# First norm's tokens of groups 3 to 8 transposed on TensorE instead of by DMA, in a transformer layer on 8 cores

### What is the reference?

```python
def _L0_attn_ref(x, Wq, bq, Wk, bk, Wv, bv, Wo, bo):      # 16 heads of 64, causal
    q = (x @ Wq.T + bq).reshape(B, T, H, D).transpose(0, 2, 1, 3)
    ...
    attn = jnp.einsum('bhqd,bhkd->bhqk', q, k) / scale
    attn = jnp.where(causal, attn, -inf)
    attn = jax.nn.softmax(attn, axis=-1)
    out = jnp.einsum('bhqk,bhkd->bhqd', attn, v)
    return out.transpose(0, 2, 1, 3).reshape(B, T, H * D) @ Wo.T + bo

def _L0_ffn_ref(x, W1, b1, W2, b2):                        # d_ff = 4096
    # quantize: clip(round(W / (mean|W| + eps)), -1, 1)
    h = jax.nn.relu(x @ quantize(W1).T + b1)
    return h @ quantize(W2).T + b2

x = x + _layernorm(_L0_attn_ref(_layernorm(x), ...))
x = x + _layernorm(_L0_ffn_ref(_layernorm(x), ...))
```

### Which lines change?

All 32 tiles go the way of the first eight: `tr` becomes a TensorE job of eight 128x128 transposes into a PSUM bank, followed by a VectorE copy into `s_ln1T`. In the first stage that is eight more jobs in the ring of six banks (tiles 8 to 15); in the attention stage sixteen more jobs of the stream (tiles 16 to 31), each transpose counted as 0.3 of a matmul in the budget. The 24 transposing DMAs, their semaphores and SyncE's waits for them go. The outputs of attention (`s_oT`) and the tokens of the feed-forward (`s_ln3T`) are still transposed by DMA.

```diff
     def tr(t):
         if pending and pending[0] == t:
             apply1()
-        if t < 8:
-            qjob("tr", t)
-        else:
-            qs.append(("trd", t))
+        qjob("tr", t)
...
-    mms = {"v": DC, "k": DC, "q": DC, "gam": 1, "wo": DC, "ff1": DC, "ff2": FC}
+    mms = {"tr": DC, "v": DC, "k": DC, "q": DC, "gam": 1, "wo": DC, "ff1": DC, "ff2": FC}
...
             job = stream[0]
-            if job[0] == "tr":
-                steps.append(("trd", job[1]))
-                stream.pop(0)
-                continue
...
-            k = min(max(1, int(state["budget"] + 0.5)), mms[job[0]] - state["mm"])
+            c = 0.3 if job[0] == "tr" else 1.0
+            k = min(max(1, int(state["budget"] / c + 0.5)), mms[job[0]] - state["mm"])
...
-            state["budget"] -= k
+            state["budget"] -= k * c
...
-            def transpose_ln1(t):
-                g = t // 4
-                e.wait_ge(v_ln1, t + 1)
-                job = ("q", g - 2, 7)
-                e.wait_ge(*((t_q, q_no[job] + 1) if job in q_no else (t_f, f_no[job] + 1)))
-                e.dma_start_transpose(
-                    s_ln1T[g % 2][:].rearrange("p (c x) -> p c x", c=DC)[:, :, (t % 4) * 128:(t % 4 + 1) * 128],
-                    s_ln1[t % 4][:]).then_inc(m_trd[t % 4], 16)
...
                     _, g, tl, half = job
-                    if g < 2:
-                        result_wait(e, ("tr", 4 * g + tl))
-                    else:
-                        e.wait_ge(m_trd[tl], 16 * (g - 1))
+                    result_wait(e, ("tr", 4 * g + tl))
...
-                    if job[0] in ("v", "k", "q"):
+                    if job[0] in ("tr", "v", "k", "q"):
                         m = proj(job, bank, k0, k1)
...
-                if t >= 12:
-                    e.wait_ge(m_trd[t % 4], 16 * ((t - 8) // 4))
-                elif t >= 4:
-                    e.wait_ge(t_q, q_no[("tr", t - 4)] + 1)
+                if t >= 4:
+                    job = ("tr", t - 4)
+                    e.wait_ge(*((t_q, q_no[job] + 1) if job in q_no else (t_f, f_no[job] + 1)))
...
-                    if job[0] in ("v", "q"):
+                    if job[0] in ("tr", "v", "q"):
                         proj_out(job, bank, v_f)
```

More of the change, by code:

```diff
@@ L535, in build_program @@
         m_otr = [sem("m_otr0"), sem("m_otr1")]
-        m_trd = [sem(f"m_trd{i}") for i in range(4)]
         m_ln3 = [sem(f"m_ln3_{i}") for i in range(4)]
@@ L643, in store @@
                     e.dma_start(dst, s_stK[k % NST][:]).then_inc(m_stK[k % NST], 16)
-            def transpose_ln1(t):
-                g = t // 4
-                e.wait_ge(v_ln1, t + 1)
-                job = ("q", g - 2, 7)
-                e.wait_ge(*((t_q, q_no[job] + 1) if job in q_no else (t_f, f_no[job] + 1)))
-                e.dma_start_transpose(
-                    s_ln1T[g % 2][:].rearrange("p (c x) -> p c x", c=DC)[:, :, (t % 4) * 128:(t % 4 + 1) * 128],
-                    s_ln1[t % 4][:]).then_inc(m_trd[t % 4], 16)
             for s in steps_q:
-                if s[0] == "trd":
-                    transpose_ln1(s[1])
-                elif s[0] == "ldx1":
+                if s[0] == "ldx1":
                     load_x(s[1])
```

### What does the profiler show before the change?

One profiled execution on the slowest core, in us unless ns is written; L12 is line 12 of the kernel. 1 busy time (PEld: TensorE's weight loads), 2 busy tenths in 40 slices (PEclk: granted clock), 3 DMA queues, 4 the chain that ended last, 5 costly groups with the idle time before them and its releaser, 6 DMA issues.

```text
span 2118.0 us, 47780 instructions; the slowest of 8 cores (2102.9 to 2118.0 us)
## 1 busy us (share of the span) xinstructions
PE 2009.0 (95%) x17006; PEld 1014.3 (48%) x17006; DVE 956.5 (45%) x1636; ACT 1354.5 (64%) x1638; POOL 162.5 (8%) x292
## 2 busy tenths in 40 slices
PE   5998997999878979999999999999999999999997
PEld 2433453554434545555555555555555544444443
DVE  5454654545567774333533253234333440623403
ACT  3554885887756777777887788778877833122130
POOL 3100010011111110000000000000000000100000
PEclk9999999999989989999999999999999999999999
DMA  8998898996897675422742165225622440513302
GB/s 264 313 216 236 263 224 248 216 232 193 212 222 211 192 214 141 136 72 62 166 144 73 58 147 140 86 62 133 149 87 64 127 120 11 146 53 78 102 1 70
DMA packets 251699, 311.64 MB, mean 147 GB/s; under 512 B 140496, under 2 KB 173264, under 8 KB 251472
## 3 DMA queue, kind: packets, MB, share of 16 engines
q1 hardware_dynamic: 209616, 158.87, 32.0%
q0 software_dynamic: 41856, 149.71, 22.9%
HBM read 220.95 MB, written 67.37 MB: 136 GB/s over the span
## 4 chain that ended last, share of the span: by engine, by line
PE 83%; issue 4%; DMA 4%; ACT 3%; DVE 3%; SPq 2%; POOL 0%; ACTq 0%; DVEq 0%; POOLq 0%
PE pF L937 17%; PE pF L947 16%; PE pS L876 13%; PE pO L896 11%; PE pS L947 6%; PE pF L826 5%; PE pS L937 5%; PE pF L932 4%; PE pF L820 3%; ACT s_PT L1253 3%; PE pS L826 2%; SPq L652 2%; DMA s_kv<-KV 1%; PE pS L932 1%; DMA s_oT<-O 1%
## 5 line engine op out<-in xcount | busy, mean ns | idle before, releaser
L1253 ACT ACTIVATE s_PT<-pS,s_cneg 128x1024 bf16<-128x1024 f32 (+3 forms) x1152 | 1137.7, 1041 | 315.3 <-PE pS L876 312.6
L896 PEld LDWEIGHTS pO<-s_kv,s_PT 128*128 128x128 bf16 x8448 | 340.0, 98 | 147.7 <-issue 17.9
L876 PE MATMUL pS<-s_q,s_kv 64*128 64x512 bf16 (+3 forms) x2304 | 357.1, 369 | 34.9 <-ACT s_PT L1253 19.7
L937 PE MATMUL pF<-s_ln3T,s_w1q 128*128 128x512 bf16 x1544 | 369.5, 381 | 2.8 <-DMA s_ln3T<-s_ln 2.8
L896 PE MATMUL pO<-s_kv,s_PT 128*128 128x65 bf16 x8448 | 358.1, 194 | 6.6 <-DVE s_PT L1062 2.5
L947 PE MATMUL pF<-s_w2q,s_hT 128*128 128x512 fp8e4 x1472 | 349.4, 380 | 0.4 <-issue 0.2
L1128 DVE TENSOR_SCALAR s_hT<-pF,s_b1T 128x512 bf16<-128x512 f32 x160 | 120.0, 750 | 261.7 <-PE pF L937 260.1
L937 PEld LDWEIGHTS pF<-s_ln3T,s_w1q 128*128 128x128 fp8e4 x1544 | 136.1, 98 | 194.6 <-issue 56.5
L947 PEld LDWEIGHTS pF<-s_w2q,s_hT 128*128 128x128 bf16 x1472 | 130.9, 98 | 180.8 <-issue 45.3
L1193 ACT ACTIVATE s_rstd<-s_st,s_eps 128x1 f32<-128x1 f32 x128 | 37.6, 294 | 259.1 <-DVE s_st L966 259.0
L876 PEld LDWEIGHTS pS<-s_q,s_kv 64*128 64x128 bf16 x2304 | 111.1, 93 | 112.9 <-issue 66.8
(11 more groups left out here) (106 smaller groups left out, 1412.1 us busy)
## 6 DMA issues: line engine op xcount, KB each, us to landing
s_kv<-KV SPq DMA_DIRECT2D x288, 260.0 KB, 3.3
s_gbuf<-w POOLq DMA_DIRECT2D x128, 512.0 KB, 6.0
s_xb<-x SPq DMA_DIRECT2D x32, 512.0 KB, 7.3
s_xr<-x POOLq DMA_DIRECT2D x32, 512.0 KB, 6.1
X<-s_z POOLq DMA_DIRECT2D x32, 512.0 KB, 4.2
s_tb<-X POOLq DMA_DIRECT2D x32, 512.0 KB, 5.9
y<-s_y POOLq DMA_DIRECT2D x32, 512.0 KB, 3.0
KV<-s_stV SPq DMA_DIRECT2D x16, 528.0 KB, 6.2
```

Of the source, the lines that this page charges most:

```text
L876: m = e.matmul(pS[n % 2][:, par * 512 + lo:(par + 1) * 512], kv[ro, (c % 4) * 128:(c % 4 + 1) * 128], s_q[q % 3][ro, lo:512], start=True, ...
L896: m = e.matmul(pO[par][:, t * 128:t * 128 + 65], s_PT[n % 4][:, par * 512 + t * 128:par * 512 + (t + 1) * 128], kv[:, vo:vo + 65], start=( ...
L937: m = e.matmul(bank, s_w1q[:, fc * 1024 + k * 128:fc * 1024 + (k + 1) * 128], s_ln3T[:, k * 512:(k + 1) * 512], start=(k == 0), stop=(k == ...
L1253: e.activation(hv(s_PT[n % 4][:])[:, :, lo:512], hv(pS[n % 2][:])[:, :, lo:512], AF.Exp, bias=s_cneg[:, pr:pr + 1], scale=0.125).then_inc( ...
```

### What were the times without the change?

| | |
|---|---|
| median of 3 runs (lowest to highest) | 2125.38 us (2123.51 to 2125.51) |
| profiled execution: its time, span of its slowest core | 2119.79 us, 2118.0 us |
| spans of the 8 cores | 2102.9 to 2118.0 us |
| TensorE matmuls busy | 2009.0 us (95%), 17006 of them |
| VectorE, ScalarE busy | 956.5 us (45%), 1354.5 us (64%) |
| chain that ended last | TensorE 83%, issue 4%, DMA 4%, ScalarE 3%, VectorE 3%, SyncE's queue 2% |

### What was predicted before the run?

TensorE was taken to bound nearly everything, with the DMA engines competing up to 480 us. The terms summed as 10 + 2 - 3.5 - 4 - 8 - 5 = -8.5 us, giving 2117 us, range 2103 to 2133 us.

### Did it help?

The edit hardly moved the run time (+0.47%).

| | before | changed |
|---|---|---|
| median of 20 runs | 2121.99 us | 2134.23 us |
| ratio to before, 95% interval | | 1.0047 (1.0032 to 1.0063) |
| profiled execution: its time, span of the slowest core | 2119.79 us, 2118.0 us | 2127.16 us, 2125.3 us |
| spans of its 8 cores | 2102.9 to 2118.0 us | 2102.0 to 2125.3 us |

The time lies 1 us above the predicted range (2103 to 2133 us) and on the other side of the forecast, which was faster.

What follows compares the result with a forecast made beforehand.

Steps and rivals of the forecast that it cites:

- 10 us for 192 transposes on TensorE: On TensorE's path: 24 tiles of 8 transposes, 0.052 us each, a quarter of a 512-column matmul, add 10 us.
- 2 us for waits for banks: The 24 copies fall to a VectorE with room, but a following job may wait for its bank: 2 us added.
- 4 us for the hole at 170 us: First stage: of 5 us lost at 170 us, 4 were counted as due to SyncE's queue of transposing DMAs.
- 3.5 us for direct waits: The direct waits for the 24 removed transposing DMAs, 3.5 us, go.
- 8 us for a K and V load: Near 330 us: fewer transposes before it leave less DMA backlog, saving 8 of the 11.3 us wait.
- 5 us for smaller waits and the lower clock: Smaller waits and the lower clock after them, counted as 5 us saved.
- fewer transfers ahead would shorten what TensorE waits for later: Up to 480 us, where DMA engines compete: fewer transposes mean less backlog; 8 us and 5 us were counted on it.
- The rule that extra TensorE work reaches the end in full: From 800 us on TensorE is busy 199.07 of 200 us, so added matmul time reaches the end in full.
- the 8.5 us of the forecast: Whole kernel: the sum of all terms, -8.5 us, to about 2117 us; chance of faster 0.58.
- The slower case that was named: Wait near 330 us comes from other loads; only 3.5 + 4 us return against 12: about 2132 us; slower 0.27.

### Why was the prediction wrong?

**The main cause.** The kernel became slower because single cores end late, not because its cores do more. The median core ended at 2113.2 us with the change and at 2113.9 us before it; but 19% of the cores, against 4%, ended after 2126 us, and the time is that of the slowest of eight. The late cores that a profile caught lose their time between 600 and 700 us, where the DMA engines are full (a share of 1.05 from 660 to 670 us) and TensorE waits for a transfer: 13.85 us for the transposing DMA of the feed-forward's first tokens in the profiled run. That this is an overload of the stretch, and not one late transfer, three runs show. With the first feed-forward job planned ten steps behind its tokens, not two, that wait was gone, but 21% of the cores were still late and waited for K and V instead. With eleven weight slabs quantized and loaded earlier, no core was late, and the kernel took 2108.0 us, 0.84% less than the one before on the same chip. With the traffic put back as plain copies, and VectorE's work left out, nearly all cores were late again, 2137.4 us.

**How the change leads there.** This is argued more than shown. The runs point to the price of the transposes in the plan. The budget charges each of sixteen tiles 2.4 matmuls, and that moves the output projection's loads, the second norm and its transposing DMAs 10 to 14 chunks of attention on. The kernel before with that charge alone, still transposing by DMA, had 14% late cores and, in its profile, three waits of 16 to 23 us for the feed-forward's tokens; but its time, 2127.8 us, was not clear of the kernel before. The changed kernel without the charge had no core over 2130 us; but there all cores ended some 7 us later, and it took 2129.2 us. So the change did not pay by either plan: without the charge all cores are later, with it the median core is level and some are late. Why the later place is the worse one is open: the weight slabs are loaded there at about the same rate, and which transfers collide was not found.

**Step by step.** The prediction added 10 us for 192 transposes on TensorE and 2 us for waits for banks. The 10 us were right: eight in a row took 0.45 us on TensorE, 11 us for 24 tiles. The 2 us were too small. With the transposes on TensorE, no charge for them and all other work in place, the stretch between the first and the seventeenth pair of heads held seven tiles' transposes more and took 130.7 us, not 125.5, some 0.7 us a tile with the waits that come with it (attention goes through 64 pairs of heads, eight for each group of tokens): an estimated 12 us for the attention stage's sixteen tiles alone, as much as the sum had for all 24. How the charge gives that back to the median core was not found.

It took off 4 us for the hole at 170 us. Right: with the change that stretch was busy for 9.95 of 10 us, and attention's first pair was done at 190.2 us, not 194.1, the transposes of eight more tiles included.

It took off 3.5 us for direct waits, 8 us for a K and V load and 5 us for smaller waits and the lower clock. The direct waits did go. The other two are the step that failed: that fewer transfers ahead would shorten what TensorE waits for later. TensorE's waits, in the median of eight cores of one profile each:

| wait | before | charge alone | changed | changed, no charge |
|---|---|---|---|---|
| K and V, 105 to 345 us | 9.6 us | 10.3 us | 5.8 us | 9.0 us |
| attention's outputs `s_oT`, 340 to 700 us | 7.2 us | 10.8 us | 10.9 us | 4.9 us |
| VectorE, 600 to 700 us | 6.8 us | 9.6 us | 10.1 us | 9.0 us |

The K and V wait gave back 3.8 us, not 8 (the 11.3 us of the forecast were those of the worst core), and with the other work left in place, in the kernel without the charge, only some 0.6. The smaller waits grew: that for the transposed outputs of attention by 3.7 us, that for VectorE by 3.3 us; and at 332 us, where the granted clock had been 0.55, it was 0.57. So most of what was won before 345 us was lost again by 700 us. Mark by mark (median of eight cores, when VectorE divides a pair's output by its sums; pair 0 is the first):

| pair | before | charge alone | changed | slabs moved too |
|---|---|---|---|---|
| 0 | 194.1 us | 194.7 us | 190.2 us | 191.4 us |
| 16 | 319.6 us | 321.6 us | 320.1 us | 321.3 us |
| 24 | 454.6 us | 452.1 us | 451.1 us | 454.4 us |
| 32 | 646.5 us | 638.3 us | 638.3 us | 635.0 us |
| 38 | 803.9 us | 809.1 us | 803.3 us | 792.0 us |

At pair 32 the changed kernel seems 8 us ahead, but so is the plan with the charge alone, which only puts work off. By pair 38, where the plan before and the changed one stand at the same job again, the lead is 0.6 us.

The rule that extra TensorE work reaches the end in full held: without the charge, pair 38 came 9.0 us later, and from there to the end every kernel takes 1306 to 1312 us. On the median core the whole comes to a draw and not to the 8.5 us of the forecast. What decided the sign is that the sum was made on one core and its result given as the kernel's time, with no term for single cores that end late. The slower case that was named (the K and V wait stays whole, 2132 us) met the time within 3 us by luck: that wait shrank, and the time came from elsewhere.

### What carries over to other kernels?

When the time is that of the slowest of several cores, compare the cores' spans over many runs before any sum: a change that leaves the median core alone can still lose by a few late ones. Charging work to a planned budget moves all that comes after it; look at what the moved stretch will meet, above all where the DMA share is near 1 and TensorE needs a transfer soon after its issue. Work that can be done at any time, such as loading and quantizing weights here, belongs outside that stretch: with it moved, the changed kernel took 0.84% less than the one before, where the change alone took 0.47% more.

### What was not expected of the hardware?

While copies on GpSimd's queue were under way, SyncE's queue was slow as well: a transposing DMA whose issue took 1.23 us in the same plan without the copies took 17.27 us with them. The Trainium skill's page "DMA: Bandwidth & Descriptors", section "Issuing engines are not separate DMA queues", says that DMAs of all issuing engines run on the same 16 DMA engines and interleave; this trace agrees in so far as the traffic of one queue, eleven copies of 512 KB, delays the transfers of another.

Late cores come in neighbours: of 40 late cores in 26 runs of the changed kernel, 22 had their partner in the pair (0 and 1, 2 and 3, and so on) late as well, 55%, where 19% of all cores are late, and 22% of the cores outside the pair in the same runs. What the pairs share is not shown by any run here.

Eight transposes of 128x128 in a row pass TensorE in 0.45 us (changed kernel, core 7: the eight, then what follows them):

```profile
456.97 0.61 PE L792 MATMUL pF<-s_ident,s_ln 128*128 128x128 bf16 x8
457.42 0.65 PE L871 MATMUL pO<-s_kv,s_PT 128*128 128x65 bf16 x16
```

The Trainium skill's page "VectorE: DVE Perf Modes", section "The three transpose paths", gives 390 ns for one such transpose; in a row of eight, the rows here show 56 ns for each (0.45 us by 8), less than a sixth of that. Each is 219 ns long in the median of this trace (its end is modelled), so the next starts before it ends.
